# A second mixture product split into two parts of the tokens: gathers, products and output stores interleaved, and four logits banks

## The chip, the cores and the metric

The kernel runs on one NeuronCore of one Trainium2 chip. The metric is device time in microseconds (us) for one launch. Five engines work in parallel and meet only at semaphores: TensorE (PE; its weight loads are listed apart as PEld), VectorE (DVE), ScalarE (ACT), GpSimd (POOL) and SyncE (SP). Transfers issued by SP and ACT, and the indirect ones issued by POOL, run on the core's 16 DMA engines.

## The reference

Images and text of 32 batches become 2176 tokens of 192 features, pass one attention layer, and then a mixture of matrices, which is what the change is about:

```python
w_fk, _ = topk_sparsify(softmax(logits_fk), 4)       # 128 weights a token, 4 not zero
w_rk, _ = topk_sparsify(softmax(logits_rk), 4)
all_h   = einsum('bsd,ndr->bsnr', x, f_know)         # 128 matrices of 192 x 128
h       = einsum('bsnr,bsn->bsr', all_h, w_fk)
all_out = einsum('bsr,nrd->bsnd', h, r_know)         # 128 matrices of 128 x 192
out     = einsum('bsnd,bsn->bsd', all_out, w_rk)     # and the residual is added
```

Each token needs four of 128 first matrices and four of 128 second ones, so the kernel sorts 8704 token copies by matrix, twice.

## The kernel before

The tokens form 17 tiles of 128 (`NT = 17`; below, "tile i" is such a token tile). Everything after attention runs in six stages, one after the other, each engine's stream being written out by hand; nothing but program order and semaphores sets the order.

**Routing.** For each tile, SP loads the rows, DVE and POOL make the statistics, ACT normalises (`t_norm`), PE turns the tile (L1050), multiplies by the routing weights (`t_query`, L1058), and by the embeddings into a logits bank (`t_logits`, L1066). DVE takes the eight largest logits (L1337), their indices (L1345) and marks the first four (L1353); POOL makes a one-hot of the marks (`t_hot`, L628); ACT exponentiates (`t_exped`, L827 and L830). PE counts, for each token and matrix, how many earlier tokens chose that matrix (`t_position`): the last row of the running count `place` in float32 (L1074) plus two bf16 products (L1075, L1078), all in one bank, which ACT copies out to `place` (L836) before the next. There are two logits banks (2 and 5), so the logits of tile i+1 wait until ACT has exponentiated those of tile i-1.

**Tables and slots.** From the counts the kernel works out how many 128-row slot tiles each matrix needs. Every matrix has one ("main") slot tile, and 68 more ("spill") are dealt out to the matrices with more than 128 rows: `TILES` is 196, in 49 groups of four. `find_slots(i)` on DVE then finds the eight row numbers of each token of tile i, four for each of the two products, and POOL scatters each token row to four rows of `slots_x` (L644).

**First product.** For each slot tile: rows in (POOL queue), two transposes and two products on PE (L1121, L1130), a copy of the transposed tile on DVE (L1447), the result copied out by ACT (L860) and stored to `slots_h`.

**First gathers and spreads.** POOL gathers four rows of `slots_h` for each token (`fetch`, L652), DVE adds them up by weight (`sum_back`, L1467 and L1470), POOL scatters the sum to four rows of `slots_g` (`spread_hidden`, L659). SP meanwhile loads the 128 second matrices to SBUF (`r_all`).

**Second product.** The same over 49 groups of `slots_g`, one transpose and one product of 192 columns for a slot tile, into `slots_y`. The matrices of the 32 main groups are in `r_all`; those of the 17 spill groups are loaded by SP from HBM, picked by numbers that it reads from `tile_e` (`load_spill`, L425 and L429).

**Second gathers.** POOL gathers four rows of `slots_y` for each token, DVE adds them and the residual (L1479), SP stores the output.

## Time and profile before

| | us |
|---|---|
| median of three runs (1304.79 to 1317.88) | 1306.42 |
| the profiled execution's own time | 1308.85 |
| its span, from the first to the last instruction | 1307.2 |
| images, text and attention | 0 to 527 |
| routing and tables | 527 to 633 |
| slots and scatter | 633 to 736 |
| first product | 736 to 905 |
| first gathers and spreads | 905 to 1081 |
| second product | 1083 to 1211 |
| second gathers, sums, stores | 1211 to 1307 |

Over the whole span PE is busy 58%, DVE 57%, POOL 44% and ACT 26% of the time, and no engine is busy all through: each stage has a limit of its own, so the stages have to be read one by one.

### The profile page before, as it was taken

The page shows a single profiled execution, that of the slowest core. Times are in us where ns is not written, and L with a number is a line of the kernel's source. Part 1 is how long each engine was busy: PE and PEld are TensorE (multiplying, and loading weights), DVE is VectorE, ACT ScalarE, POOL GpSimd, SP SyncE. Part 2 cuts the span into 40 slices and gives each one's busy share as a digit, 9 for nine tenths or more (in the row PEclk, how much of TensorE's full clock was granted, in tenths as well). Part 3 has the DMA queues.
Part 4 walks back from the last instruction along what each step waited for, and adds up shares of the span by engine and source line. Part 5 has one row for each costly group of instructions (what it writes and reads, how often), then busy time and mean ns, then how long its engine had stood idle before and what let it go on. Part 6 is the DMA issues. An engine that isn't in the chain of part 4 may idle for free.

```text
span 1307.2 us, 23716 instructions
## 1 busy us (share of the span) xinstructions
PE 752.4 (58%) x5467; PEld 684.8 (52%) x5467; DVE 750.8 (57%) x4632; ACT 336.1 (26%) x1109; POOL 574.6 (44%) x827
## 2 busy tenths in 40 slices
PE   4789988989898997556100389885000006986000
PEld 4788878888888885344100388884000005875000
DVE  1399999999999996333756455442211103643333
ACT  0234334334334332355000133232000003543000
POOL 3245445444444442233366411112777772220775
PEclk9778878787787555566555699997555557999555
DMA  5123222333222220100311499998821115998343
GB/s 181 31 98 117 83 101 84 112 117 132 104 82 83 84 85 7 32 19 4 81 67 66 140 325 330 322 297 309 332 61 52 50 52 172 337 327 302 109 118 87
DMA packets 86160, 179.60 MB, mean 137 GB/s; under 512 B 14481, under 2 KB 48977, under 8 KB 85937
## 3 DMA queue, kind: packets, MB, share of 16 engines
q1 hardware_dynamic: 52848, 91.29, 20.9%
q0 software_dynamic: 19104, 55.21, 13.6%
q10 hardware_dynamic: 14112, 32.12, 6.6%
q14 instruction: 71, 0.57, 0.2%
q8 instruction: 25, 0.41, 0.1%
HBM read 98.18 MB, written 80.38 MB: 137 GB/s over the span
## 4 chain that ended last, share of the span: by engine, by line
DVE 31%; PE 22%; issue 17%; POOL 15%; DMA 8%; SPq 4%; another core or an unknown queue 2%; ACT 1%; DVEq 0%; POOLq 0%; ACTq 0%
DVE work L1222 12%; POOL early L652 9%; DVE top L1216 9%; PE bank L1130 7%; POOL slots_g L659 4%; PE bank L1121 4%; DVE s_hit L1414 3%; SPq L429 2%; DMA early<-in_f_know 2%; DMA early<-slots_g 2%; PE bank L1066 1%; PE bank L892 1%; PE bank L951 1%; POOL slots_x L644 1%
## 5 line engine op out<-in xcount | busy, mean ns | idle before, releaser
L1121 PE MATMUL bank<-ident,early 128*96 128x128 f32 (+1 forms) x588 | 136.0, 287 | 327.6 <-DMA early<-slots_g 185.5
L1121 PEld LDWEIGHTS bank<-ident,early 128*96 128x96 f32 (+1 forms) x588 | 83.9, 162 | 338.8 <-issue 313.1
L1447 DVE COPY m_xT<-bank 96x256 f32<-96x256 f32 (+1 forms) x392 | 139.2, 356 | 174.0 <-PE bank L1121 129.5
L860 ACT ACTIVATE m_y<-bank 128x128 f32<-128x128 f32 (+1 forms) x392 | 108.7, 304 | 473.0 <-PE bank L1130 275.0
L1222 DVE MATCH_REPLACE8 work<-top,work 102x68 f32<-102x68 f32 x1024 | 204.7, 212 | 0.0
L1130 PE MATMUL bank<-early,m_xT 96*128 96x128 f32 (+1 forms) x920 | 156.4, 291 | 0.0
L1216 DVE MAX8 top<-work 102x8 f32<-102x68 f32 x1024 | 145.4, 213 | 3.2 <-ACT tru L739 1.9
L1130 PEld LDWEIGHTS bank<-early,m_xT 96*128 96x128 f32 (+1 forms) x920 | 127.9, 197 | 2.2 <-issue 0.2
L1467 DVE TENSOR_SCALAR g_sum<-early,weights 128x128 f32<-128x128 f32 (+1 forms) x34 | 11.4, 334 | 195.3 <-DMA early<-slots_h,s_all 142.3
L892 PE MATMUL bank<-xa,early 128*96 128x144 f32 x512 | 103.5, 356 | 18.0 <-DVE early L1240 16.9
L892 PEld LDWEIGHTS bank<-xa,early 128*96 128x96 f32 x512 | 93.3, 205 | 19.4 <-issue 16.9
L644 POOL DMA_INDIRECT slots_x<-xn_all,s_all x68 | 67.9, 998 | 43.0 <-DVE s_all L1427 23.5
L973 PE MATMUL bank<-v,pT 68*68 68x17 f32 x768 | 75.5, 249 | 15.0 <-ACT pT L764 15.0
L973 PEld LDWEIGHTS bank<-v,pT 68*68 68x68 f32 x768 | 73.7, 195 | 17.5 <-ACT pT L764 17.5
L592 POOL TENSOR_TENSOR sc<-work,tru 102x544 f32<-102x544 f32 x32 | 42.7, 1333 | 90.5 <-ACT work L777 90.4
L652 POOL DMA_INDIRECT early<-slots_h,s_all x68 | 65.2, 959 | 39.0 <-issue 20.4
L667 POOL DMA_DIRECT2D early<-slots_x x49 | 26.5, 541 | 125.6 <-PE bank L1121 123.9
L652 POOL DMA_INDIRECT early<-slots_y,s_all x68 | 65.5, 964 | 34.8 <-issue 20.4
L1222 DVE MATCH_VALUE_LOAD work<-top,work 102x8 f32 x1024 | 80.2, 78 | 0.0
L659 POOL DMA_INDIRECT slots_g<-g_sum,s_all x68 | 66.5, 978 | 20.7 <-issue 20.7
L540 POOL TENSOR_TENSOR qbd<-qk,head_mask 96x408 f32<-96x408 f32 x64 | 54.3, 868 | 28.8 <-ACT qk L726 28.8
L667 POOL DMA_DIRECT2D early<-slots_g x49 | 26.4, 541 | 91.8 <-PE bank L1121 86.4
(169 smaller groups left out, 1564.3 us busy)
## 6 DMA issues: line engine op xcount, KB each, us to landing
slots_x<-zero SPq DMA_DIRECT2D x28, 672.0 KB, 4.0
early<-slots_x POOLq DMA_DIRECT2D x49, 384.0 KB
slots_y<-m_y ACTq DMA_DIRECT2D x49, 384.0 KB, 4.5
slots_g<-zero SPq DMA_DIRECT2D x28, 448.0 KB, 4.9
slots_h<-m_y ACTq DMA_DIRECT2D x49, 256.0 KB, 6.2
early<-slots_g POOLq DMA_DIRECT2D x49, 256.0 KB
early<-in_f_know SPq DMA_DIRECT2D x32, 384.0 KB, 6.3
r_all<-in_r_know SPq DMA_DIRECT2D x16, 768.0 KB
```

Source lines behind the costliest of these rows:

```text
L540: last = nc.gpsimd.tensor_tensor(qbd[:, g], qk[:, par, g, :].unsqueeze(1).to_broadcast([HALF, HH, S]), head_mask[:].unsqueeze(2).to_broadc ...
L644: nc.gpsimd.indirect_dma_start(slots_x, bass.IndirectOffsetOnAxis(s_all[:, 0, i, k:k + 1], 0), xn_all[:, i, :], None).then_inc(sem[f"sent{ ...
L652: nc.gpsimd.indirect_dma_start(g_in[:, i % DEPTH, k, 0:width], None, src, bass.IndirectOffsetOnAxis(s_all[:, r - 1, i, k:k + 1], 0)).then_ ...
L659: nc.gpsimd.indirect_dma_start(slots_g, bass.IndirectOffsetOnAxis(s_all[:, 1, i, k:k + 1], 0), g_sum[:, i % DEPTH, 0:R], None).then_inc(se ...
L860: nc.scalar.activation(buf[:, d, t, :], bank[2 + t][:, 0:width], ACT.Copy).then_inc(sem[f"m_done{r}"], 1)
L892: nc.tensor.matmul(half, wa[:, 4 * a + c, e * HALF:(e + 1) * HALF], xa[:, :, a:a + 2 * GRID - 1:2, c:c + 2 * GRID - 1:2], start=(a == 0 an ...
L973: last = nc.tensor.matmul(ps_pt[0:S, head * (HD + 1):(head + 1) * (HD + 1)], pT[:, g, h * S:(h + 1) * S], v[:, par, head, :], start=True, ...
L1121: last = nc.tensor.transpose(turn_bank[t][0:rows, c * P:(c + 1) * P], (m_x if r == 0 else m_h)[:, d, t, c:halves * rows:halves], ident[:])
L1130: last = nc.tensor.matmul(bank[2 + t][:, 0:width], m_xT[0:rows, t, c * P:(c + 1) * P], matrix, start=(c == 0), stop=(c == halves - 1))
L1216: last = nc.vector.max(top8[:, c, :], work[:, par, c, :])
L1222: last = nc.vector.match_replace(work[:, par, c, :], top8[:, c, :], work[:, par, c, :], TAKEN)
L1447: nc.vector.tensor_copy(m_xT[0:rows, t, 0:halves * P], turn_bank[t][0:rows, 0:halves * P]).then_inc(sem[f"m_xt{r}"], 1)
```

## The change

The 17 token tiles are split into part 0 (tiles 0 to 6) and part 1 (tiles 7 to 16), for the second product alone. Each part has its own `slots_g` and `slots_y` and its own tables, with half slot tiles of 64 rows: 128 main and 56 spill halves in part 0, 128 and 80 in part 1. Two halves share one 128-row tile, so the parts have 23 and 26 groups, again 49 together; in each part 16 groups are main. A main tile takes two products with 64 weight columns each, one into partitions 0 to 63 of the bank and one into 64 to 127 (`m_halves`). A spill tile takes two products with 128 weight columns each, half of them zeros, added in the bank. All second matrices now come from `r_all`: PE itself reads the numbers of the spill matrices, eight a group.

The order of the work changes with it. POOL still gathers and spreads all 17 tiles, the spread now one tile behind the gather instead of two. As soon as the seven tiles of part 0 are spread, its product starts, and DVE puts the copies of that product between the sums of tiles 7 to 16 (`beside`). When tile 16 is spread, the product of part 1 starts, and DVE puts its copies between the output sums of tiles 0 to 6, whose gathers wait for part 0's stores. The outputs of tiles 7 to 16 come last. The row loads of the second product move from the POOL queue to SP, where those of part 1 stand between the output stores. The copies of the second product on DVE, its copies and stores on ACT, and its products on PE are written out in full, without loops.

In the routing there are four logits banks; the running count is kept as a bf16 sum of one-hots on POOL (`t_seen`) and enters by one bf16 product in place of a float32 and a bf16 one, into two banks in turn; the four chosen logits of all tiles are exponentiated at once after the loop; PE turns tile i+2 ahead of the logits of tile i+1. `find_slots` is split by product: the four numbers for the first one are found ahead of the scatter, the four for the second one beside the first gathers.

```diff
 SLOTS = TILES * P
+HALVED = P // 2
+PARTS = ((0, 7), (7, NT))
+SPILLS = (SPILL,) + tuple((end - first) * P * K4 // HALVED for first, end in PARTS)
+SPILL_AT = (0, SPILLS[0], SPILLS[0] + SPILLS[1])
+PART_ROWS = ((NE + SPILLS[1]) * HALVED, (NE + SPILLS[2]) * HALVED)
 PT = HEADS * (HD + 1)
 FIRST, LAST = 4, 24
...
+PART_GROUPS = (PART_ROWS[0] // (GROUP * P), PART_ROWS[1] // (GROUP * P))
+PART_MAIN = NE * HALVED // (GROUP * P)
+FIRST_GROUP = (0, PART_GROUPS[0])
...
         def logits_of(i):
 
-            return bank[2 if i % 2 == 0 else 5][:, 0:2 * NE].rearrange("p (r n) -> p r n", r=2)
+            return bank[(2, 5, 6, 7)[i % 4]][:, 0:2 * NE].rearrange("p (r n) -> p r n", r=2)
...
+            def store_out(i):
                 sp.wait_ge(sem["summed2"], i + 1)
                 sp.dma_start(out_rows[i * P:(i + 1) * P, :], g_sum[:, i % DEPTH, :]).then_inc(sem[f"out_done{i % DEPTH}"], 16)
                 if i + 2 < NT:
                     load_res(i + 2)
+
+            def load_sums(g, n):
+
+                j = FIRST_GROUP[g] + n
+                d = j % DEPTH
+                if j >= DEPTH:
+                    sp.wait_ge(sem["m_turn1"], (j - DEPTH + 1) * GROUP)
+                rows = slots_g[g][n * GROUP * P:(n + 1) * GROUP * P, :]
+                sp.dma_start(m_h[:, d], rows.rearrange("(p t) d -> p t d", p=P)).then_inc(sem[f"h_in{d}"], 16)
+
+            load_res(0)
+            load_res(1)
+            for g, (first, end) in enumerate(PARTS):
+                sp.wait_ge(sem["summed1"], end)
+                for d in range(DEPTH):
+                    sp.wait_ge(sem[f"spread{d}"], 16 * K4 * in_turn(d, end))
+                for n in range(DEPTH):
+                    load_sums(g, n)
+                stored = 0
+                for n in range(PART_GROUPS[g]):
+                    if n + DEPTH < PART_GROUPS[g]:
+                        load_sums(g, n + DEPTH)
+                    while g == 1 and (stored + 1) * PART_GROUPS[g] <= (n + 1) * PARTS[0][1]:
+                        store_out(stored)
+                        stored += 1
...
             def t_one_hot(i):
 
+                if i >= 2:
+                    pool.wait_ge(sem["t_pos"], i - 1)
+                if i >= 1:
+                    pool.wait_ge(sem["t_hot"], i)
+                    if i == PARTS[1][0]:
+
+                        nc.gpsimd.tensor_tensor(seen_before[:], t_seen[:, (i - 1) % 2, 1], t_hot[:, (i - 1) % 3, 1], ALU.add)
+                        nc.gpsimd.memset(t_seen[:, i % 2, 1], 0.0)
+                        nc.gpsimd.tensor_tensor(t_seen[:, i % 2, 0], t_seen[:, (i - 1) % 2, 0], t_hot[:, (i - 1) % 3, 0], ALU.add).then_inc(sem["t_seen"], 1)
+                    else:
+                        nc.gpsimd.tensor_tensor(t_seen[:, i % 2], t_seen[:, (i - 1) % 2], t_hot[:, (i - 1) % 3], ALU.add).then_inc(sem["t_seen"], 1)
                 pool.wait_ge(sem["t_marked"], i + 1)
-                if i >= 3:
-                    pool.wait_ge(sem["t_pos"], i - 1)
...
                 fetch(1, i, slots_h, R)
-                if i >= DEPTH - 2:
-                    spread_hidden(i - DEPTH + 2)
-            for i in range(NT - DEPTH + 2, NT):
-                spread_hidden(i)
...
+            for g, (first, end) in enumerate(PARTS):
+                for d in range(DEPTH):
+                    pool.wait_ge(sem[f"m_out{d}"], 16 * (in_turn(d, GROUPS) + in_turn(d, FIRST_GROUP[g] + PART_GROUPS[g])))
+                for i in range(first, end):
+                    fetch(2, i, slots_y[part_of(i)], D)
...
             def t_logits(i):
                 pe.wait_ge(sem["t_qd"], i + 1)
-                if i >= 2:
-                    pe.wait_ge(sem["t_exped"], i - 1)
-                    pe.wait_ge(sem["t_marked"], i - 1)
+                if i >= 4:
+                    pe.wait_ge(sem["t_exped"], i - 3)
+                    pe.wait_ge(sem["t_marked"], i - 3)
                 nc.tensor.matmul(logits_of(i).rearrange("p r n -> p (r n)"), t_q[:], emb_t[:], start=True, stop=True).then_inc(sem["t_logit"], 1)
 
             def t_position(i):
 
+                at = bank[3 + i % 2][:, 0:2 * NE]
                 if i < NT:
                     pe.wait_ge(sem["t_hot"], i + 1)
+                if i >= 2:
+                    pe.wait_ge(sem["t_placed"], i - 1)
+                if i == NT:
+                    nc.tensor.matmul(bank[3 + NT % 2][:, 2 * NE:3 * NE], ones_b[:], seen_before[:], start=True, stop=True)
                 if i >= 1:
-                    pe.wait_ge(sem["t_placed"], i)
-                    nc.tensor.matmul(bank[3][:, 0:2 * NE], last_f[:], place[:, i - 1].rearrange("p r n -> p (r n)"), start=True, stop=False)
-                    last = nc.tensor.matmul(bank[3][:, 0:2 * NE], last_b[:], t_hot[:, (i - 1) % 3].rearrange("p r n -> p (r n)"),
-                                            start=False, stop=(i == NT))
+                    pe.wait_ge(sem["t_seen"], i)
+                    last = nc.tensor.matmul(at, ones_b[:], t_seen[:, i % 2].rearrange("p r n -> p (r n)"), start=True, stop=(i == NT))
                 if i < NT:
-                    last = nc.tensor.matmul(bank[3][:, 0:2 * NE], upper_b[:], t_hot[:, i % 3].rearrange("p r n -> p (r n)"),
-                                            start=(i == 0), stop=True)
+                    last = nc.tensor.matmul(at, upper_b[:], t_hot[:, i % 3].rearrange("p r n -> p (r n)"), start=(i == 0), stop=True)
                 last.then_inc(sem["t_pos"], 1)
...
+            def turn_second(j, t):
+                d = j % DEPTH
+                if t == 0:
+                    pe.wait_ge(sem[f"h_in{d}"], 16 * (j // DEPTH + 1))
+                if j >= 1:
+                    pe.wait_ge(sem["m_xt1"], (j - 1) * GROUP + t + 1)
+                nc.tensor.transpose(turn_bank[t][:, 0:P], m_h[:, d, t, :], ident[:]).then_inc(sem["m_turn1"], 1)
+
+            def multiply_second(j, t, matrices, spill):
+
+                pe.wait_ge(sem["m_xt1"], j * GROUP + t + 1)
+                if j >= 1:
+                    pe.wait_ge(sem["m_done1"], (j - 1) * GROUP + t + 1)
+                for h, matrix in enumerate(matrices):
+                    if spill:
+                        last = nc.tensor.matmul(bank[2 + t][:, 0:D], m_xT[:, t, h * P:(h + 1) * P], matrix, start=(h == 0), stop=(h == 1))
+                    else:
+                        last = nc.tensor.matmul(bank[2 + t][h * HALVED:(h + 1) * HALVED, 0:D], m_halves[:, t, h, :], matrix, start=True, stop=True)
+                last.then_inc(sem["m_mm1"], 1)
+
+            def second_product(g, j, matrices, spill):
+                stop = FIRST_GROUP[g] + PART_GROUPS[g]
+                for t in range(0, GROUP, AHEAD):
+                    for ahead in range(t + AHEAD, t + 2 * AHEAD):
+                        if ahead < GROUP:
+                            turn_second(j, ahead)
+                        elif j + 1 < stop:
+                            turn_second(j + 1, ahead - GROUP)
+                    for now in range(t, t + AHEAD):
+                        multiply_second(j, now, matrices[2 * now:2 * now + 2], spill)
+
+            pe.wait_ge(sem["r_in"], 16 * (NE // R_CHUNK))
...
+                    turn_second(FIRST_GROUP[g], t)
+                for jj in range(PART_GROUPS[g]):
+                    if jj < PART_MAIN:
+                        matrices = [r_all[:, jj * 2 * GROUP + e, :] for e in range(2 * GROUP)]
+                    else:
+                        at = SPILL_AT[1 + g] + (jj - PART_MAIN) * 2 * GROUP
+                        numbers = nc.values_load_multi_w_load_instructions(
+                            tile_e[0:1, at:at + 2 * GROUP], engines=[mybir.EngineType.PE], min_val=0, max_val=NE - 1,
+                            skip_runtime_bounds_check_because="tile_e is a count of matrices, cut off at NE - 1")[1]
+                        matrices = [r_all[:, bass.ds(e, 1), :].squeeze(1) for e in numbers]
+                    second_product(g, FIRST_GROUP[g] + jj, matrices, jj >= PART_MAIN)
...
+            def turned_second(j):
+
+                for t in range(GROUP):
+                    dve.wait_ge(sem["m_turn1"], j * GROUP + t + 1)
+                    if j >= 1:
+                        dve.wait_ge(sem["m_mm1"], (j - 1) * GROUP + t + 1)
+                    nc.vector.tensor_copy(m_halves[:, t], turn_bank[t][:, 0:P].rearrange("p (h s) -> p h s", h=2)).then_inc(sem["m_xt1"], 1)
...
+            def first_sums(i):
+
+                find_slots(1, i)
                 sum_back(1, i, R)
-            turned_tiles(1, P, 1)
-            for i in range(NT):
+
+            def beside(g, tiles, step):
+
+                done = 0
+                for n in range(PART_GROUPS[g]):
+                    turned_second(FIRST_GROUP[g] + n)
+                    while done < len(tiles) and (done + 1) * PART_GROUPS[g] <= (n + 1) * len(tiles):
+                        step(tiles[done])
+                        done += 1
+                assert done == len(tiles)
+
+            def output(i):
                 sum_back(2, i, D)
+
+            for i in range(*PARTS[0]):
+                first_sums(i)
+            beside(0, range(*PARTS[1]), first_sums)
+            beside(1, range(*PARTS[0]), output)
+            for i in range(*PARTS[1]):
+                output(i)
...```

In the routing, PE's order for one tile was this (`ident` is the identity matrix, `emb_t` the embeddings, `w_rt` the routing weights):

```order
L1066 MATMUL bank<-emb_t,t_q 128x256
L1050 MATMUL bank<-ident,xn_all 96x128 x2
L1074 MATMUL bank<-place,last_f 128x256
L1075 MATMUL bank<-t_hot,last_b 128x256
L1078 MATMUL bank<-t_hot,upper_b 128x256
L1058 MATMUL bank<-t_xT,w_rt 128x128 x2
```

and the changed kernel has this for one tile at the same place of PE:

```order
L1088 MATMUL bank<-ident,xn_all 96x128 x2
L1104 MATMUL bank<-emb_t,t_q 128x256
L1117 MATMUL bank<-t_seen,ones_b 128x256
L1119 MATMUL bank<-t_hot,upper_b 128x256
L1096 MATMUL bank<-t_xT,w_rt 128x128 x2
```

The transposes moved ahead of the logits, and the float32 product with `place` is gone.

On DVE, the end of the last first-product sum was followed by all copies of the second product, in a loop:

```order
L1467 TENSOR_SCALAR g_sum<-early,weights 128x128
L1470 SCALAR_TENSOR_TENSOR g_sum<-early,weights,g_sum 128x128 x3
L1447 COPY m_xT<-bank 128x128 x4
L1450 UNCONDITIONAL_BRANCH
```

and in the changed kernel DVE goes from the sum of tile 6 into this, where `L1543` are the copies of part 0's groups and the rest is the slot search and the sum of tile 7:

```order
L1563 SCALAR_TENSOR_TENSOR g_sum<-early,weights,g_sum 128x128 x3
L1543 COPY m_xT<-bank 128x2x64 x12
L1485 SCALAR_TENSOR_TENSOR s_over<-place,base 128x128
L1487 TENSOR_TENSOR s_at<-s_over,place 128x128
L1490 SCALAR_TENSOR_TENSOR s_hit,s_f<-iota_e,idf,s_at 128x128 x4
L1494 SCALAR_TENSOR_TENSOR s_i<-idf,s_f 128x4
...
L1503 ISA s_all<-s_i 128x8
L1560 TENSOR_SCALAR g_sum<-early,weights 128x128
L1563 SCALAR_TENSOR_TENSOR g_sum<-early,weights,g_sum 128x128 x3
L1543 COPY m_xT<-bank 128x2x64 x8
```

So three groups are copied ahead of the sum of tile 7, and two or three ahead of each later one.

On PE, a spill group of the second product in the changed kernel reads its eight numbers in one load and sets an address (`ISA`) ahead of each product:

```order
L1225 TENSOR_LOAD tile_e
L1191 MATMUL bank<-ident,m_h 128x128 x2
L1200 ISA
L1200 MATMUL bank<-r_all,m_xT 128x192
L1200 ISA
L1200 MATMUL bank<-r_all,m_xT 128x192
```

Before, such loads stood on SP, ahead of a DMA for each matrix.

## Rows read from the trace of the kernel before

**Rows 1.** Windows by stage: busy time by engine, granted clock, DMA share, GB/s

```profile
905.00:1086.00 181.00, 2.78 (x10) 2.27 (x11) 24.02 (x72) 0.38 (x2) 134.02 (x141) 0.50 0.37 128
...
1094.00:1212.00 118.00, 95.27 (x570) 82.45 (x570) 55.28 (x191) 54.20 (x193) 24.66 (x45) 0.95 0.91 307
1212.00:1307.00 95.00, 0.00 (x0) 0.00 (x0) 33.88 (x85) 0.00 (x0) 64.53 (x67) 0.50 0.38 104
```

**Rows 2.** Chain that ended last, routing: start us, us, what

```profile
533.99 1.22 PE bank L1066 x2
...
552.38 1.78 issue
554.15 1.19 PE bank L1066 x2
...
556.62 0.21 PE bank L1075
...
557.05 0.87 PE bank L1058 x4
557.94 0.38 ACT t_q L819
...
620.48 0.68 PE bank L1066 x2
```

**Rows 3.** The same chain: the first tile's statistics, the last tile's marks

```profile
529.27 0.20 POOL t_mv L617
...
530.22 0.28 POOL t_mv L621
...
621.19 0.51 DVE t_top L1337 x2
...
623.11 0.86 POOL t_hot L628
```

**Rows 4.** Timeline of POOL, scatter: the first and last of three waits

```profile
670.18 1.04 POOL L644 DMA_INDIRECT slots_x<-xn_all,s_all  x1 [1.18 <-DVE s_all L1427]
...
714.18 0.96 POOL L644 DMA_INDIRECT slots_x<-xn_all,s_all  x1 [4.47 <-DVE s_all L1427]
```

**Rows 5.** Chain that ended last, slot search: two tiles one after the other

```profile
646.08 2.27 DVE s_hit L1414 x16
650.14 2.27 DVE s_hit L1414 x16
```

**Rows 6.** Costliest groups of the page, POOL: gathers and spreads

```profile
L652 POOL DMA_INDIRECT early<-slots_h,s_all x68 | 65.2, 959 | 39.0 <-issue 20.4
...
L659 POOL DMA_INDIRECT slots_g<-g_sum,s_all x68 | 66.5, 978 | 20.7 <-issue 20.7
```

**Rows 7.** Timeline from the last sum to the second product

```profile
1064.98 1.13 DVE L1470 SCALAR_TENSOR_TENSOR g_sum<-early,weights,g_sum 128x128 f32<-128x128 f32 x3
...
1079.89 2.22 POOL L667 DMA_DIRECT2D early<-slots_g  x4 [1.56 <-DMA slots_g<-g_sum,s_all]
1083.22 0.87 PE L1121 MATMUL bank<-ident,early 128*128 128x128 f32 x3 [183.40 <-DMA early<-slots_g]
```

**Rows 8.** Chain that ended last, second product: one product at each clock

```profile
1096.76 0.64 PE bank L1130 x2
...
1102.09 0.33 PE bank L1130 x2
...
1102.53 0.33 PE bank L1130 x2
```

**Rows 9.** Costliest groups of the page: weight loads of the products

```profile
L1130 PEld LDWEIGHTS bank<-early,m_xT 96*128 96x128 f32 (+1 forms) x920 | 127.9, 197 | 2.2 <-issue 0.2
```

**Rows 10.** DMA issues of the page: KB each, us to landing

```profile
slots_y<-m_y ACTq DMA_DIRECT2D x49, 384.0 KB, 4.5
```

**Rows 11.** Timeline: the first of the second gathers

```profile
1210.97 1.00 POOL L652 DMA_INDIRECT early<-slots_y,s_all  x1 [14.41 <-DMA slots_y<-m_y]
```

**Rows 12.** Line L425 on SP's queue: duration ns min/median/max

```profile
L425 SPq TENSOR_LOAD <-tile_e x34: 293/304/1763, 831.6 to 1198.1; - x34
```

404 lines of the change are left out of this document (200 added, 204 removed).

## The prediction

> **What bounds the kernel now.** I read the stages first, since no engine is busy throughout. The windows by stage [rows 1] list, after the length, the busy time of PE, PEld, DVE, ACT and POOL with counts, then clock, DMA share and GB/s. In the first gathers POOL works 134 of 181 us and PE 2.8; in the second gathers POOL works 64.5 of 95 us and PE not at all; in the second product PE works 95 of 118 us, the DMA engines are at 0.91, and POOL does little. So POOL and PE take turns, and a stage's end is the next one's start. POOL's price is in the page's groups [rows 6]: a gather is 959 ns and a spread 978 ns, each with 0.30 us of issue behind it (20.4 and 20.7 us over 68), so 1.26 and 1.28 us; four gathers for one token tile are 5.04 us, four spreads 5.13, both 10.17. 136 of them are 172.5 us: the gather stage is POOL from end to end.
>
> Then the chain of waits for the routing [rows 2, 3]. Logits of the first tile start at 533.99 and of the last at 620.48: 86.5 us for 16 steps, 5.41 a step. In each step PE waits 1.78 us just ahead of the logits (552.38), though the query that they read is ready: that is the wait for the bank that ACT still exponentiates. The timeline of the scatter [rows 4] shows POOL waiting three times for DVE's slot search, 1.18 us in the first and 4.47 in the last, 9.5 together.
>
> **Routing.** Four banks take the wait for the exponentials out of the loop, so I look for what comes late next. Logits to one-hot: the largest logits are found by 621.70, the one-hot starts at 623.11 and takes 0.86. But POOL now adds the previous one-hot to the running sum ahead of it, and POOL's statistics of a later tile come first, 529.27 to 530.50, 1.23 us, and cannot start before DVE has taken the peaks. The add has no row; the nearest is the one-hot itself, the same 128 x 256 on the same engine, 0.86, and I take that; it would be 0 if it ran wholly in POOL's idle time. The path from one logits product to the next but one: logits 1.19, peaks and last statistics step 0.7, statistics 1.23, add 0.86, one-hot 0.86, gaps 0.35 (estimate, from the hundredths between these rows), two bf16 products 0.42, query 0.87, ACT 0.38, gaps 0.15: 7.0 us for two steps, 3.5 a step. 16 x (5.41 - 3.5) = **-30**. Bounds: 2.9 a step without the add and with the warm logits of 0.68 (-40), and no change at all (0).
>
> **Tables and scatter.** A third count, a third product and a few short steps, all on the path: +2.5, an estimate from short steps of 0.20 and 0.28 us [rows 3] and from half of a 1.19 logits product; bounds 1 and 5. The slot search for one product has half the hits. A tile took 4.06 us (646.08 to 650.14) with 2.27 of hits [rows 5]; halved, 1.14 less, and 0.3 less for the two halved arrays ahead: 2.6. POOL needs 5.04 a tile, so DVE gets ahead by 2.4 us a tile and covers stalls such as the 4.47 one: the three waits go, less their 0.3 of issue, -8.6, and the first slots come 1.4 earlier. **-10**; bounds -4 and -11.
>
> The first product is not touched: 0. The other half of the search (2.6 us a tile) now stands on DVE beside POOL's 10.17 a tile, hidden there; uncovered, it is charged where it shows, below.
>
> **From the first gather to the end**, 402 us before (905 to 1307.2). I count from the first gather.
> - POOL's eight gathers and seven spreads until tile 6 is spread: 8 x 5.04 + 7 x 5.13 = 76.2.
> - From POOL's last spread to PE's first transpose: 1083.22 less 1078.33 (1079.89 less the 1.56 idle ahead of it) [rows 7], 4.9, landing and row load. SP loads now; I keep it. At 81.1.
> - The copies of three groups stand on DVE ahead of the slot search and sum of tile 7, and POOL's next spread waits for that sum. A tile of the product is a transpose and two products: at the full clock 0.44 from one product to the next (1102.09 to 1102.53), 0.33 of it the product [rows 8], so 0.44 + 0.33 = 0.77 a tile, 3.06 a group. The first products at 1.2 GHz take 0.64. Two groups with such a start, and the third's transposes, are 9.6; search and sum 2.6 + 0.3 + 1.13 = 4.0, rounded to 4.3 with gaps. At 95: POOL has by then gathered tile 8 and stood 14 us.
> - Ten spreads and eight gathers left: 91.6, at 186.6. Is POOL the limit? PE and DVE must do 2.3 groups between two sums: 7.0 us of PE, and about 2.4 us in which PE has used up its transposed tiles while DVE searches and sums: 9.4 against 10.17. Yes, by 0.8 us a tile.
> - Landing and row load again, 4.9: at 191.5.
> - Part 1: 26 x 3.06 = 79.7; the start at half the clock 2.5 (estimate: eight products of 0.64 instead of 0.33); a register load for ten spill groups, 0.3 us in the median and 1.76 at worst on SP [rows 12], 3.5; and 8 for DVE and ACT code that is now written out in full (a choice between 0 and 20: two waits as long as the 4.47 us that DVE cost POOL in the scatter [rows 4], where its code is written out too). 93.7, at 285. Its rows and stores, 640 KB a group, need 2.1 us at 307 GB/s: less than PE. Seven gathers of part 0 (35 us) and seven sums lie beside it.
> - Copy and store of the last group, 0.3 + 4.5 [rows 10]: at 290.
> - Ten token tiles: 40 x 1.26 = 50.4, and the tail. Before, 1210.97 [rows 11] to 1307.2 were 96.2 for 68 gathers, 85.7 of it gathers: tail 10.5. End at **351**, 51 earlier.
>
> Sum: -30 + 2.5 - 10 - 51 = -88.5. The profiled execution took 1308.85 (span 1307.2 and 1.65 around it), so 1220; it lay 2.4 above the median of the runs shown, which gives **1218**.
>
> **A rule against a row.** In the rows a product of 0.33 starts when the one before it ends, none beside another [rows 8], and so I add the two halves. TensorEngine Tiling (Array Packing) in the Trainium skill, section Tiling Modes, says that different tiles can load weights and multiply in parallel; the two 64-column halves of a main tile are such tiles, no run here shows them yet, and by that rule my main tiles are too dear. The same section says that a change of tiling mode drains the engine, and between whole-array transposes and halves there are four changes a group, so by that they are too cheap. What each would do here, from rows:
>
> **Rivals.**
> - *Halves side by side.* Main tiles cost 0.44, so a main group is held by its 640 KB, 2.1 us, instead of 3.06: 16 x 0.96 = 15 less in part 1; part 0 stays with POOL. 1203. For it: the halves share no weight columns and no output partitions. Against: no row.
> - *Halves with bare weight loads.* The mean weight load is 0.2 us [rows 9], hidden now behind products. If each change between transposes and halves leaves one bare, a main group costs 0.8 more, if all half loads stand bare, 1.6 more: 13 to 26 in part 1. In part 0, 13 main groups after the third: 10 to 21, less 7 of slack; with a clock that sags in the gaps a few more. +16 to +42, middle 1247.
> - *The routing does not shrink* (POOL's add is slow, or another bank wait takes over): 1218 + 30 = 1248. Against: POOL's sum of work in a step, 1.23 + 0.86 + 0.86 and gaps, is 3.2.
> - *Slower: PE at 1.2 GHz all through.* If the pauses while DVE searches and sums keep PE's clock down, a tile costs twice 0.11 and 2 x 0.64, 1.5, and a group 6.0. Part 1: 26 x 2.94 = 76 more; the 20 groups of part 0 after the third: 59 more, less 7 of slack. 1218 + 128 = 1346. It decides against the change from 5.15 us a group on: 46 x 2.09 less 7 eats the 89. Against: the stage before granted 0.95 with its pauses [rows 1], and in part 1 PE has no long ones.
>
> **How the numbers follow.** Forecast 0.52 (1195 to 1238 with its own bounds), halves side by side 0.2, bare loads 0.17, routing as before 0.06, slow clock 0.03, the rest (stalls of written-out code beyond 20 us) 0.02. Leaving out the slow clock, the top of the bare loads and the few best cases of the side-by-side halves (routing at 2.9 as well), the range is 1188 to 1262. Differences within 1% cannot be told from none here. Faster by over 1% is all but the slow clock and a part of the rest: 0.95; same 0.02; slower 0.03.
>
> **What would show it.** In the changed profile: routing logits 3 to 4 us apart; POOL's scatter without waits; one pause of POOL of 10 to 20 us after tile 6 is spread, and then gathers and spreads 10.2 a tile until tile 16; PE busy in gaps in part 0 and without gaps for 80 to 95 us in part 1; 40 gathers after its last store. I am wrong if POOL waits for sums again and again in part 0 (bare loads, or a low clock in that window), if part 1 is below 75 us (side by side) or above 105, or if the logits stay over 5 us apart.

## The result and the profile after

The change makes the kernel faster, by 37 us and not by 88: 1272.63 us (median of ten runs, 1267.71 to 1279.09) against 1309.81, ratio 0.9724, 95% interval 0.9691 to 0.9756. The forecast of 1218 and its range up to 1262 missed. The profiled execution took 1270.17 us, 50 more than the 1220 of the prediction's sum.

Two places make up the 50. The first gather starts at 879.4 instead of 905.4, 26.0 us earlier where 37.5 were counted. And from there on, in us after the first gather:

| mark | predicted | measured |
|---|---|---|
| part 0's first transposes | 81.1 | 89.1 |
| part 1's first transposes | 191.5 | 238.7 |
| first of the last 40 gathers | 290 | 331.2 |
| end | 351 | 389.1 |

The routing first. PE's logits in the timeline of the changed kernel (start us, us, engine, line, operation), which answer to [rows 2]:

```profile
533.59 1.22 PE L1104 MATMUL bank<-emb_t,t_q 128*128 128x256 f32 x2
...
555.07 1.22 PE L1104 MATMUL bank<-emb_t,t_q 128*128 128x256 f32 x2
559.41 1.22 PE L1104 MATMUL bank<-emb_t,t_q 128*128 128x256 f32 x2
...
601.47 1.22 PE L1104 MATMUL bank<-emb_t,t_q 128*128 128x256 f32 x2 [0.46 <-ACT t_q L849]
```

They stand 4.34 us apart in most steps, 67.9 us in all against 86.5: 18.6 less, where 30 were counted. What lies between two of them stands in the chain of waits of the same kernel (start us, us, what):

```profile
560.89 0.28 DVE top L1406
561.17 0.09 DVE t_mv L1400
...
561.33 0.20 POOL t_mv L642
...
561.60 0.57 POOL t_mv L644
...
562.27 0.28 POOL t_mv L646
...
562.63 0.56 ACT xn_all L836
...
563.23 0.66 PE bank L1088 x2
563.89 1.10 PE bank L1104 x2
```

The marks, the one-hot and the running sum, on which the prediction built its 7.0 us for two steps, are not in it. The loop is another. DVE finds the largest logits (L1406) and aggregates the statistics of a later tile only behind them (L1400); POOL (three steps) and ACT (L836) normalise that tile's rows; PE transposes them (L1088), and PE's next logits (L1104) stand behind those transposes. Tables, scatter and first product together give 7.4 us, as the counted 2.5 - 10 did.

Now the second product beside the gathers. The windows of the four stages behind the first gather (columns as in [rows 1]):

```profile
879.00:969.00 90.00, 0.48 (x3) 0.51 (x4) 24.56 (x124) 0.00 (x0) 62.08 (x64) 0.50 0.49 183
969.00:1118.00 149.00, 83.10 (x459) 54.72 (x457) 59.77 (x292) 29.23 (x92) 73.13 (x77) 0.68 0.43 134
1118.00:1211.00 93.00, 73.68 (x520) 53.32 (x520) 37.57 (x139) 32.47 (x104) 23.97 (x26) 0.92 0.72 222
1211.00:1268.50 57.50, 0.00 (x0) 0.00 (x0) 19.39 (x50) 0.00 (x0) 38.10 (x40) 0.50 0.35 100
```

In the second, with part 0 beside the gathers, neither POOL (73 of 149 us) nor PE (83) nor DVE (60) is busy throughout: POOL is not the limit. The page's groups say whom it waits for, ahead of the spreads and in the scatter:

```profile
L696 POOL DMA_INDIRECT slots_g<-g_sum,s_all x68 | 66.8, 983 | 81.8 <-DVE g_sum L1563 50.4 <-issue 31.4
...
L681 POOL DMA_INDIRECT slots_x<-xn_all,s_all x68 | 65.8, 967 | 38.0 <-issue 20.1
```

50.4 us of waits for sums, in eight waits, where [rows 6] has none. Two of them, 8.9 us, lie ahead of part 0; the other six, 41.4 us, lie in the second window and are about the 39 us by which that window is too long. The one pause of 14 us that the prediction counted is there besides, 12.1 us, put under issue. DVE is late because it stands idle itself. Its timeline, first ahead of part 0 and then in it (in brackets the idle time ahead and what ended it):

```profile
931.68 0.35 DVE L1490 SCALAR_TENSOR_TENSOR s_hit<-iota_e,idf,s_at 128x128 f32<-128x128 f32 x1
932.24 0.08 DVE L1490 DVE_READ_ACCUMULATOR s_hit<-iota_e,idf,s_at 128x1 f32 x1 [0.21 <-issue]
942.06 0.16 DVE L1494 SCALAR_TENSOR_TENSOR s_i<-idf,s_f 128x4 int32<-128x4 f32 x1 [9.73 <-remote]
943.46 0.17 DVE L1497 TENSOR_SCALAR s_i<-s_i 128x4 int32<-128x4 int32 x1 [1.24 <-DVE s_i L1494]
...
993.55 0.49 DVE L1543 COPY m_xT<-bank 128x128 f32<-128x128 f32 x2 [5.66 <-remote]
1004.14 0.89 DVE L1543 COPY m_xT<-bank 128x128 f32<-128x128 f32 x4 [10.09 <-remote]
```

L1494 waits for nothing but DVE's own hits, done at 932.32, and starts 9.7 us later; the releaser is given as unknown ("remote"). The four copies at 1004.14 wait for transposes that PE had ended at 996.1, 8 us before; the sum of a tile stands behind them, and POOL's next spread behind that sum. In part 0 alone DVE stands idle for 44.5 us ahead of its copies in eight such waits. They are 6% of the chain that ended last, where before they were 2%:

```profile
DVE 35%; PE 29%; issue 14%; POOL 9%; another core or an unknown queue 6%; DMA 5%; ACT 1%; SPq 1%; DVEq 1%; POOLq 0%; ACTq 0%
```

They all come from the scatter on, and all while POOL issues indirect DMAs.

The granted clock of the second window, 0.68 on average between the two levels of 0.5 (1.2 GHz) and 1, is low too, and that was a sign that the prediction had named. After a stop PE's eight records for the halves of a pair of tiles take 1.55 us, and 0.87 once the clock is up. But PE stood idle for 66 of the 149 us, so the clock is the smaller part.

### The profile page after: what moved, and what is told of

Read it like the earlier page. It is cut to its first block, busy times and chain, and to the rows that moved or that the text cites. A ratio compares the mean times of both kernels' runs of the same rounds, so it can differ in the third digit from the quotient of the medians.

```text
span 1268.5 us, 23743 instructions
## 1 busy us (share of the span) xinstructions
PE 804.4 (63%) x5829; PEld 701.3 (55%) x5829; DVE 761.1 (60%) x4775; ACT 330.4 (26%) x1042; POOL 557.0 (44%) x795
## 4 chain that ended last, share of the span: by engine, by line
DVE 35%; PE 29%; issue 14%; POOL 9%; another core or an unknown queue 6%; DMA 5%; ACT 1%; SPq 1%; DVEq 1%; POOLq 0%; ACTq 0%
DVE work L1294 12%; DVE top L1288 9%; PE bank L1168 6%; PE bank L1202 4%; POOL early L689 3%; PE bank L1160 3%; PE bank L1200 3%; DVE s_hit L1490 2%; POOL slots_x L681 2%; PE bank L1191 2%; PE bank L930 2%; DVE g_sum L1563 1%; PE bank L989 1%; PE bank L1104 1%
## 5 line engine op out<-in xcount | busy, mean ns | idle before, releaser
L1160 PE MATMUL bank<-ident,early 128*96 128x128 f32 x392 | 78.9, 284 | 117.9 <-DMA early<-slots_x 101.3
L1543 DVE COPY m_xT<-bank 128x128 f32<-128x128 f32 x196 | 47.5, 286 | 151.9 <-remote 54.8
L1526 DVE COPY m_xT<-bank 96x256 f32<-96x256 f32 x196 | 82.3, 421 | 84.4 <-PE bank L1160 82.1
L908 ACT ACTIVATE m_y<-bank 128x192 f32<-128x192 f32 x196 | 61.7, 331 | 271.6 <-PE bank L1202 160.1
L1160 PEld LDWEIGHTS bank<-ident,early 128*96 128x96 f32 x392 | 55.2, 170 | 122.7 <-issue 116.7
L1168 PE MATMUL bank<-early,m_xT 96*128 96x128 f32 x784 | 122.5, 280 | 0.0
L1191 PE MATMUL bank<-ident,m_h 128*128 128x128 f32 x196 | 46.8, 328 | 106.3 <-DMA m_h<-slots_g 106.2
L886 ACT ACTIVATE m_y<-bank 128x128 f32<-128x128 f32 x196 | 53.5, 277 | 212.5 <-PE bank L1168 210.2
L1168 PEld LDWEIGHTS bank<-early,m_xT 96*128 96x128 f32 x784 | 105.6, 196 | 0.3 <-DVE m_xT L1526 0.2
L1202 PE MATMUL bank<-r_all,m_xT 128*64 128x192 f32 x512 | 69.6, 400 | 54.2 <-DVE m_xT L1543 30.6
L696 POOL DMA_INDIRECT slots_g<-g_sum,s_all x68 | 66.8, 983 | 81.8 <-DVE g_sum L1563 50.4
L689 POOL DMA_INDIRECT early<-slots_y,s_all x68 | 65.1, 957 | 82.1 <-DMA slots_y<-m_y 40.8
L1191 PEld LDWEIGHTS bank<-ident,m_h 128*128 128x128 f32 x196 | 24.7, 158 | 130.5 <-issue 115.2
L689 POOL DMA_INDIRECT early<-slots_h,s_all x68 | 65.4, 961 | 39.7 <-issue 20.4
L681 POOL DMA_INDIRECT slots_x<-xn_all,s_all x68 | 65.8, 967 | 38.0 <-issue 20.1
L617 POOL TENSOR_TENSOR sc<-work,tru 102x544 f32<-102x544 f32 x32 | 42.7, 1333 | 89.9 <-ACT work L807 89.7
## 6 DMA issues: line engine op xcount, KB each, us to landing
early<-slots_x POOLq DMA_DIRECT2D x49, 384.0 KB, 6.6
slots_y<-m_y ACTq DMA_DIRECT2D x49, 384.0 KB
early<-in_f_know SPq DMA_DIRECT2D x32, 384.0 KB, 6.4
```

What stands on the lines that cost most here:

```text
L681: nc.gpsimd.indirect_dma_start(slots_x, bass.IndirectOffsetOnAxis(s_all[:, 0, i, k:k + 1], 0), xn_all[:, i, :], None).then_inc(sem[f"sent{ ...
L689: nc.gpsimd.indirect_dma_start(g_in[:, i % DEPTH, k, 0:width], None, src, bass.IndirectOffsetOnAxis(s_all[:, r - 1, i, k:k + 1], 0)).then_ ...
L696: nc.gpsimd.indirect_dma_start(slots_g[part_of(i)], bass.IndirectOffsetOnAxis(s_all[:, 1, i, k:k + 1], 0), g_sum[:, i % DEPTH, 0:R], None) ...
L1160: last = nc.tensor.transpose(turn_bank[t][0:HALF, c * P:(c + 1) * P], m_x[:, d, t, c:D:2], ident[:])
L1168: last = nc.tensor.matmul(bank[2 + t][:, 0:R], m_xT[0:HALF, t, c * P:(c + 1) * P], m_w[0:HALF, d, t, c * R:(c + 1) * R], start=(c == 0), s ...
L1191: nc.tensor.transpose(turn_bank[t][:, 0:P], m_h[:, d, t, :], ident[:]).then_inc(sem["m_turn1"], 1)
```

## The experiments

Below, an engine is "held" when its instructions, or the signals that they send, come late though all that they wait for is done. **Theory A**: POOL's indirect DMAs, issued back to back, hold the other engines. **Theory B**: DVE's and PE's code, written out in full, is fetched too late. **Theory C**: the traffic of the transfers does it. Times are medians; the kernel before ran at 1303 to 1310 beside them.

### What the late stretches need

*Plain rows.* Every indirect DMA from the first gather on becomes a plain one of the same size on POOL, and other rows are summed.

```diff
-    nc.gpsimd.indirect_dma_start(g_in[:, i % DEPTH, k, 0:width], None, src, ...)
+    nc.gpsimd.dma_start(g_in[:, i % DEPTH, k, 0:width], src[at:at + P, :])...
```

> The first and second gathers and the spreads take rows in order by plain DMAs from POOL instead of indirect ones (so the rows summed are not those that were chosen); bytes, signals and code of DVE and PE stay. Theory A (needs indirect DMAs): no DVE or PE wait of over 1 us on late signals from the first gather on; DVE's and PE's waits beside part 0 that no named releaser explains fall from about 79 us on the chain to below 20; total 1100 to 1180. Theory B (code) and theory C (DMA traffic as such): stretches with such waits remain in part 0, at similar length.

1140.55 us, one run; part 0 takes 103 us from its first transposes to those of part 1, not 149. DVE's copies in the list of waits (us, times, longest) lose their 54.8 us from an unknown releaser, and keep only waits for the transposes:

```profile
DVE m_xT L1543 <- PE bank L1191: 82.2, 68, 7.7
...
DVE s_i L1494 <- remote: 13.5, 4, 7.9
```

The second row is left from the scatter, which stayed indirect. With the same DVE and PE code and the same bytes, B and C fall. The plain DMAs don't come more seldom: in part 0 eight for a token tile come 0.53 us apart, with pauses of 3.4 to 7.8 us between the tiles, some 9 us a tile where eight indirect ones take 10.2. So the indirect form is needed.

*No overlap.* DVE copies part 0 only behind all 17 sums.

```diff
-            for i in range(*PARTS[0]):
+            for i in range(NT):
                 first_sums(i)
-            beside(0, range(*PARTS[1]), first_sums)
+            beside(0, (), first_sums)
```

> DVE does the copies of part 0 only after the sums of all 17 tiles, so part 0's product no longer runs beside first gathers. Theory A: POOL's waits in the first gathers fall to the one slow stretch that the slot search makes (below 12 us), all 17 spreads end about 190 us after the first gather instead of 235, part 0 then takes 65 to 75 us and part 1 about 85: total 1295 to 1310. Theory B: the code is the same, so part 0 keeps pauses of 3 to 10 us and takes over 100 us: total 1330 to 1350.

1290.9 us (ratio to before 0.9881, 0.9842 to 0.992), 4 below A's range. Part 0 by itself is about as short as A said: from 1078 to 1143, behind the last spread, PE is busy 64.85 of 65 us at a granted clock of 1.00. Waits for sums are still 23.3 us, more than A's 12: the slot search beside the gathers pays by itself. Against the changed kernel's 0.9724, the overlap of part 0 is worth some 20 us.

*Memsets without signals* beside the first seven tiles.

```diff
             for i in range(*PARTS[0]):
                 first_sums(i)
+                for n in range(40):
+                    nc.vector.memset(fill[:, i * 40 + n:i * 40 + n + 1], 0.0)
```

> Beside the first seven tiles' gathers DVE gets 40 more short instructions per tile (one-column memsets that wait for nothing and signal nothing), 280 in all, about 20 us in the seven tiles. If the number of DVE instructions (their fetch, theory B, or their mere rate beside POOL's) makes the slow stretches, the stretch of 916 to 947 comes earlier and a second one appears before the first transposes of part 0, and the total grows by 8 us or more. Theory A by signals alone: the memsets change nothing there but their own time, which POOL's 10 us a tile hides; total 1268 to 1276.

1287.4 us, one run; POOL's waits for sums 57.8. The memsets themselves are held:

```profile
922.17 0.09 DVE L1596 MEMSET fill<- 128x1 f32 x4 [1.34 <-issue]
923.57 0.06 DVE L1596 MEMSET fill<- 128x1 f32 x1 [1.31 <-issue]
```

So not only signals come late: instructions that neither wait nor signal do too. DVE's memsets come one to five at a time, 0.7 or 1.4 us apart.

*The same in the kernel before*, which had no late stretch in its first gathers, once on DVE and once on ACT (there 30 `nc.scalar.activation` copies of one column a tile):

```diff
                 sum_back(1, i, R)
+                for n in range(40):
+                    nc.vector.memset(fill[:, i * 40 + n:i * 40 + n + 1], 0.0)
```

> The kernel before, with 40 one-column memsets on DVE behind each sum of the first gathers (they wait for nothing and signal nothing; DVE is idle there for 8 of 10 us). The kernel before has no late signal in this stage. Theory A: memsets soon stand 0.7 us or a multiple of it apart, sums come late, and POOL, which never waited for a sum here, waits for 40 us or more in all: 1340 to 1420. If only signals or only PE's instructions count, the memsets take under 2 us a tile and the time stays at 1300 to 1312.

1317.2 us, one run, below A's range though late stretches did appear: POOL waits 25.3 us for sums. A was right in kind and too dear in size.

> The kernel before, with 30 one-column copies on ACT per token tile of the first gathers, where ACT is idle, without signals; DVE's sums are as they were. If the limit is shared by the engines, DVE's sums come late though DVE has no more to do than before, POOL waits for them, and the time grows by 10 us or more. If each engine has its own limit, ACT's copies are spaced out at most, DVE's four steps of a sum stay 0.4 us apart, and the time stays at 1300 to 1312.

1341.6 us, one run, above the 1300 to 1312 that a limit for each engine by itself was to give, yet not by a shared limit: POOL does not wait for a sum, and its last spread ends 172.5 us after the first gather. ACT alone is held, one copy of 0.20 us per 1.4 us, until 17 us behind POOL's last spread (1080.0), and the second product waits for ACT. ACT's timeline:

```profile
1002.95 0.20 ACT L879 ACTIVATE fill<-eps_col 128x1 f32<-128x1 f32 x1 [1.19 <-issue]
1004.35 0.20 ACT L879 ACTIVATE fill<-eps_col 128x1 f32<-128x1 f32 x1 [1.20 <-issue]
...
1097.46 29.13 ACT L879 ACTIVATE fill<-eps_col 128x1 f32<-128x1 f32 x311 [0.49 <-issue]
```

Each engine is held by itself. With four instructions in 10 us, DVE showed nothing of it in this stage of the kernel before.

### What sets the pace

Two variants of the run on ACT: `g_in[0:64]` and `g_sum[0:64]` with 64 offsets each, and a memset of 1,024 columns on POOL ahead of each DMA.

> The kernel before with the 30 one-column copies on ACT per tile, and the first gathers and spreads move the rows of 64 partitions instead of 128 (the other half is left out); the number of indirect DMAs is the same. If the number of rows sets the pace, ACT's copies come about 0.7 us apart instead of 1.40, or are not held at all. If the number of indirect DMAs or POOL's being busy with them does, they stay 1.40 us apart as long as POOL issues one every 1.26 us.

> The kernel before with the 30 one-column copies on ACT per tile, and a memset of 1,024 columns on POOL ahead of each indirect DMA of the first gathers and spreads, so that these come 2 us or more apart instead of 1.26. If it is the rate of indirect DMAs that uses up what the other engines need, ACT's copies run freely (0.1 to 0.2 us apart) in most of the stage, and 510 of them are done before POOL's last spread. If any indirect DMA in flight holds the others, the copies stay 0.7 to 1.4 us apart.

1336.0 and 1437.0 us, one run each. 100 us in the middle of the gathers, by windows, ACT being the fourth pair; with all rows, then with half:

```profile
960.00:1060.00 100.00, 0.00 (x0) 0.00 (x0) 13.83 (x40) 14.60 (x72) 75.92 (x79) 0.50 0.18 55
```

```profile
960.00:1060.00 100.00, 0.00 (x0) 0.00 (x0) 13.49 (x40) 14.60 (x72) 74.73 (x83) 0.50 0.12 30
```

72 copies in both, 1.39 us each: the rows don't count. With the DMAs 2.2 us apart the copies run in one go, and wait only for the next sum:

```profile
1047.16 2.90 ACT L890 ACTIVATE fill<-eps_col 128x1 f32<-128x1 f32 x30 [13.42 <-DVE g_sum L1485]
1067.43 2.91 ACT L890 ACTIVATE fill<-eps_col 128x1 f32<-128x1 f32 x30 [17.37 <-DVE g_sum L1485]
```

So it is the rate of the indirect DMAs.

### What PE loses

*The slot search moved* from the gathers into the first product, whole behind every third group, and then one instruction behind each copy.

```diff
-            with dve.Fori(1, GROUPS - DEPTH + 1, DEPTH) as j:
-                ...
+            for j in range(GROUPS):
+                turned_first(j, search if j >= 1 else ())
```

> The second slot search of every tile (about 14 DVE instructions, seven of them waiting for DVE's own signal) moves from beside the first gathers into the first product, whose copies are then written out in full too. Theory A (signals of DVE and PE come late, in steps of 0.7 us, while POOL issues indirect DMAs back to back and the other engines have many instructions beside them): the slow stretch at 916 to 947 goes, the first transposes of part 0 come about 81 us after the first gather instead of 88, POOL's waits for sums fall from 50 us to about 20 to 30, total 1240 to 1255. Theory B (DVE code written in full is fetched too late): the number of DVE instructions is larger than before, so POOL's waits stay at 40 to 60 us and the total at 1270 to 1285.

> The second slot search stands in the first product one instruction at a time, one behind each copy, instead of a whole search of about 2.9 us at once (which made that product 15 us longer). Theory A, now: beside POOL's back-to-back indirect DMAs the other engines' instructions are let through only one per 0.7 us once more than a certain number of them have come, so what counts is the number of instructions beside them. The first product is then as long as in the changed kernel (167 to 172 us), and the rest as with the early search (first gather to first transposes 82 us): total 1243 to 1255. Theory B (code written in full): no gain against the changed kernel, 1268 to 1285.

1265.5 (0.967, 0.9611 to 0.9729) and 1256.0 us (0.9616, 0.9565 to 0.9667), 10 and 1 us above A's ranges and below B's. Part 0 starts 82 us after the first gather in both, and POOL's waits for sums fall to 28.5 and 28.6 us. The whole searches made the first product 15 us longer, which A had not counted, the fine ones 1. More code in full, and faster: against B again.

*Pairs of tiles* (the edit below), *whole tiles in part 0*, and *copies on ACT*:

```diff
-                for t in range(GROUP):
-                    ...
-                    nc.vector.tensor_copy(m_halves[:, t], turn_bank[t][:, 0:P]...)
+                for p in range(2):
+                    ...
+                    nc.vector.tensor_copy(m_halves[:, 2 * p:2 * p + 2], turn_bank[2 * (j % 2) + p][:, 0:2 * P]...)
```

> In addition the second product goes by pairs of tiles: two transposes in one PSUM bank, one copy of 128x256 by DVE, one eviction of 128x384 by ACT, banks alternating by group. That is 2 copies and 2 evictions a group instead of 4 and 4, and 4 signals of PE instead of 8; the products are the same. Theory A: part 0 beside the first gathers is faster, POOL's waits for sums fall by a third to a half against the kernel with the fine search alone, part 1 is at most 3 us shorter: 1225 to 1243. If PE's own matmuls and weight loads are what fills the limit, the pairs bring under 5 us.

1250.8 us (0.9548, 0.9491 to 0.9604), above the first range and, by the medians, 5 us better than without the pairs, a gain that the intervals don't tell from none; the waits for sums fall from 28.6 to 24.1 only.

> The main tiles of part 0 are multiplied whole by the first half's matrix, one product of 128 columns instead of two of 64 (so the second halves of these tiles get the wrong matrix). Signals, waits, copies and evictions stay the same. Theory A with the limit on PE's instructions: 16 groups with 16 to 20 PE instructions fewer each beside POOL, so POOL's waits for sums fall from 50 us to 25 to 38 and the total to 1245 to 1260. If the number of signals or of waits sets the loss, the total stays at 1266 to 1276, since the shorter products lie beside POOL anyway.

1261.1 us, one run, 1 us above the first range, with waits for sums of 37.2 as that theory said: 11 us less than the changed kernel. That speaks for PE's number of instructions, though the edit also takes work off PE.

> The kernel with the fine search and the pairs, and the copies of the turned rows on ACT instead of DVE, so that no sum stands behind a copy that waits for PE. Theory A with a limit for each engine by itself: DVE has only 4 instructions a tile beside the gathers, POOL's waits for sums fall below 15 us and the last spread ends 180 to 188 us after the first gather instead of 207; but PE, with no pause of POOL, goes through less of part 0 meanwhile, and part 0 ends 20 us or more after the last spread: total within 10 us of the kernel with the pairs, 1240 to 1256. If the queueing of the sums behind the copies is the loss, part 0 ends within 12 us of the last spread: total 1222 to 1236.

1297.1 us (0.9883, 0.9827 to 0.994), outside both. POOL's side came out as A said and better, 2.1 us of waits for sums and the last spread 175 us after the first gather. But part 0 then ended 78 us behind it. Two windows of 28 us beside POOL:

```profile
1009.00:1037.00 28.00, 2.17 (x10) 1.05 (x10) 4.09 (x12) 0.87 (x2) 21.46 (x22) 0.50 0.22 61
1037.00:1065.00 28.00, 2.17 (x10) 1.05 (x10) 2.74 (x8) 0.87 (x2) 17.34 (x18) 0.50 0.19 59
```

Ten matmuls and ten weight loads, one pair of tiles, in 28.0 us; undisturbed, PE does a pair in 1.17 us (its rows stand behind the points on the prediction, below). On average that is 1.40 us for each of the 20, the pace of ACT's copies above. But PE's instructions don't come 1.40 us apart. The timelines of PE and ACT in the first window:

```profile
1009.74 1.55 PE L1222 MATMUL bank<-r_all,m_xT 128*64 128x192 f32 x8 [26.55 <-issue]
1011.22 0.69 PE L1206 MATMUL bank<-ident,m_h 128*128 128x128 f32 x2
...
1031.01 0.49 ACT L922 ACTIVATE m_y<-bank 128x384 f32<-128x384 f32 x1 [21.32 <-remote]
```

PE runs the pair in one go. Its products end at 1011.29, and ACT, which waits for them and has had two instructions in 28 us, starts 19.7 us later. So here what comes late is PE's signal. In the changed kernel's part 0 PE got more done than that; it is most likely that it owed this to POOL's pauses, and that the pauses were the loss.

### The spacing, and the fastest version

A memset on POOL of some columns ahead of the indirect DMAs that lie beside the second product: alone on the changed kernel, and on the version with the fine search, pairs and the swap of the statistics below.

```diff
+            def space(beside):
+                if beside:
+                    nc.gpsimd.memset(gap[:], 0.0).then_inc(sem["pool_steps"], 1)
+                    gaps[0] += 1
+                    pool.wait_ge(sem["pool_steps"], gaps[0])
```

> The changed kernel with nothing else than the memset of 256 columns ahead of POOL's indirect DMAs beside the second product (1.57 us apart instead of 1.26). If the late instructions are the cause of what the prediction missed from the first gather on, most of POOL's 50 us of waits for sums goes (those of the slot search at 916 to 947, ahead of part 0, stay), against 72 x 0.31 = 22 us of spacing up to the last spread: the total falls by 12 to 25 us to 1247 to 1260. If the pauses have another cause, the spacing is added and the total is 1280 to 1300.

1242.3 us (0.9462, 0.942 to 0.9504), 30 less than the changed kernel, 5 below the range that was given. Its timeline of POOL, and its groups of spreads and memsets:

```profile
999.76 0.99 POOL L707 DMA_INDIRECT slots_g<-g_sum,s_all  x1 [0.28 <-POOL gap L689]
1000.75 0.33 POOL L689 MEMSET gap<- 128x256 f32 x1
1001.36 0.97 POOL L707 DMA_INDIRECT slots_g<-g_sum,s_all  x1 [0.28 <-POOL gap L689]
```

```profile
L707 POOL DMA_INDIRECT slots_g<-g_sum,s_all x68 | 67.2, 988 | 29.7 <-issue 10.8 <-POOL gap L689 10.5 <-DVE g_sum L1574 8.4
...
L689 POOL MEMSET gap<- 128x256 f32 x104 | 33.9, 326 | 13.6 <-DVE g_sum L1574 9.9 <-DVE g_sum L1583 3.6
```

The DMAs now come 1.6 us apart. Waits for the first sums (L1574) fall from 62.5, with the one under issue, to 18.3: 8.4 in the slot search ahead of part 0, and 9.9 ahead of a memset, the one pause that the prediction expected. Of the 54.8 us that DVE's copies lost by an unknown releaser nothing is left. From the first gather to the end it takes 360.6 us, spacing included, where 351 were predicted: part 0 takes 133.5 us instead of 149.6 and part 1 80.6 instead of 92.5. The clock is the smaller part of that: it is 0.74 in part 0 instead of 0.68, and PE is busy 78 us instead of 83. That the held engines are the loss in this stage is shown by this run.

*The swap*, for the routing:

```diff
+                if i + 3 < NT:
+                    t_aggregate(i + 3)
                 if 0 <= i + 1 < NT:
                     t_peaks(i + 1)
-                if i + 3 < NT:
-                    t_aggregate(i + 3)
```

> In the routing DVE aggregates the statistics of tile i+3 before it looks for the largest logits of tile i+1, not behind them. In the changed kernel logits stand 4.34 us apart, and the chain of waits there goes logits, largest logits, aggregate, three steps of POOL, normalised rows by ACT, transposes, next logits. If that loop sets the pace, the swap breaks it: logits 3.4 to 3.8 us apart, 16 x 0.5 to 0.9 = 8 to 14 us less, total 1258 to 1266. If POOL's running sum and one-hot set the pace, logits stay 4.2 us or more apart and the total at 1268 to 1278.

1259.6 us (0.9594, 0.9538 to 0.9651), 13.0 less. Logits from 535.23 to 585.86, 3.16 a step:

```profile
535.23 1.22 PE L1104 MATMUL bank<-emb_t,t_q 128*128 128x256 f32 x2
...
585.86 1.18 PE L1104 MATMUL bank<-emb_t,t_q 128*128 128x256 f32 x2 [0.46 <-ACT t_q L849]
```

> Fine search, pairs and the swapped statistics together. If the three are independent, the gain of the swap (8 to 14 us, first theory of the run with the swap alone) is taken off the kernel with the pairs: 1236 to 1244. If the routing does not move, 1248 to 1256.

> The fine search, pairs and swapped statistics, with a memset of 256 columns on POOL (about 0.24 us) ahead of each indirect DMA that lies beside the second product (the gathers and spreads of tiles 8 to 16 and the second gathers of tiles 0 to 6), so that these come about 1.5 us apart instead of 1.26. If that rate already leaves the other engines free, PE needs about 70 us for part 0 within 108 us of POOL, POOL's waits for sums beside part 0 go, the last spread comes 5 to 10 us earlier: total 1222 to 1234 against 1240. If the limit still holds at 1.5 us, POOL's pauses stay and 17 us of memsets come on top: 1242 to 1258.

> The same with 640 columns (about 0.6 us), 1.85 us apart. Between the 1.26 us that hold the engines and the 2.20 us that left ACT free, this is the middle. POOL's own time beside part 0 is then 133 us, its pauses now are 24 us on 91: if the engines are free, the total is 12 to 20 us over that with 256 columns working, 1238 to 1254, with no late signal in the stage; if they are held here too, over 1260.

> The version with 1220 us, with a memset of 32 columns instead of 256, about 1.35 us apart. If the engines are free at this rate too, POOL saves 72 x 0.2 = 14 us up to the last spread and the total is 1206 to 1216; if they are held as at 1.26 us, POOL's pauses come back and the total is 1235 to 1250; between the two if they are held in part.

The four results. That with 256 columns is 1.5 us below its range, that with 32 between its two, the others lie inside:

| version | us | ratio to before (95%) | POOL's waits for first sums, us |
|---|---|---|---|
| the three edits | 1239.8 | 0.9471 (0.9407 to 0.9535) | 41.3, 15.2 of it under issue |
| with 32 columns, 1.4 us apart | 1229.9 | 0.937 (0.934 to 0.9401) | 34.3 |
| with 256 columns, 1.6 us apart | 1220.5 | 0.9339 (0.9303 to 0.9375) | 15.0 |
| with 640 columns, 1.9 us apart | 1248.8 | 0.9562 (0.9534 to 0.959) | 12.8 |

At 1.4 us the engines are still held in part, and POOL pauses some 6 us at a time; at 1.6 us the one pause ahead of tile 7's spread is left, 12.7 us; at 1.9 POOL only loses time. 1220.5 us is the fastest version.

## Why the prediction was wrong, point by point

- **What bounds it** (PE and POOL in turn): right for the kernel before. Two sums are slightly off (17 x 10.17 are 172.9, 4 x 0.77 are 3.08), which changes nothing.
- **Routing, -30**: failed at "the path from one logits product to the next but one", 7.0 us for two steps. The loop that set the pace, 4.34 us, goes from the next tiles' statistics on through ACT's normalising and PE's transposes (0.56 and 0.66 us), which that path left out. This cost 11.4 us. With the swap that takes the loop away the logits are 3.16 apart on average, near POOL's own sum of 3.2 that stood under the third rival.
- **Tables and scatter, -7.5**: the sum came out at -7.4, the mechanism did not. Of the three waits of POOL for DVE, 9.5 us together, that were to go, one of 5.9 us was left; DVE's halved search ran ahead and was then held. That the rest made up for it is luck.
- **First gather to part 0, 81.1**: 89.1, 8 us more. "Hidden there" for the second slot search failed: POOL waits 8.9 us for sums there, and with the search elsewhere part 0 starts at 82.
- **Part 0, "Is POOL the limit?", answered "Yes, by 0.8 us a tile"**: this failed, and it is the large part, 39 of the 47 us by which part 1 starts late. The 9.4 us of PE and DVE a tile took durations of instructions as if nothing beside them held the engines; in the run, DVE stood idle there for 44.5 us ahead of its copies, by no named releaser, and POOL waited 41.4 us for sums. The sign was there. In the first wait of [rows 4] POOL waited for a DVE that had itself stood idle, 3.92 and 1.54 us, with no named releaser, as its timeline in the kernel before shows (below). The prediction took the waits of [rows 4] for stalls of written-out code, counted 8 us of them in part 1, and none in part 0.
- **Part 1, 98.5 with its stores**: 92.5. Two errors cancel in part, by luck. A main group is 2.34 us and not 3.06, as the halves run side by side (below); and PE and DVE are held there too, beside the seven gathers of part 0. With those gathers spaced, part 1 takes 80.6, so this cost some 12 us, more than the 8 put down to code.
- **Rivals**: the halves side by side, given 0.2, is what the rows show. It did not decide the time, since in part 0 PE was held and not busy. The sign that was named for bare loads or a low clock, POOL waiting for sums again and again in part 0, did come, by a cause that stood under neither; the clock was low, 0.68, but not what set the time. That back-to-back indirect DMAs hold the other engines was not among the rivals.

DVE's timeline in the kernel before, ahead of the first wait of [rows 4]:

```profile
666.41 0.17 DVE L1418 SCALAR_TENSOR_TENSOR s_i<-idf,s_f 128x8 int32<-128x8 f32 x1 [3.92 <-remote]
...
668.51 0.17 DVE L1425 CUSTOM_DVE_ANT_0 s_i<-s_i 128x16 uint16<-128x16 uint16 x1 [1.54 <-remote]
```

PE's timeline in part 1 of the changed kernel, a pair of main tiles every 1.17 us:

```profile
1161.15 0.87 PE L1202 MATMUL bank<-r_all,m_xT 128*64 128x192 f32 x8
1161.96 0.44 PE L1191 MATMUL bank<-ident,m_h 128*128 128x128 f32 x2
1162.32 0.87 PE L1202 MATMUL bank<-r_all,m_xT 128*64 128x192 f32 x8
1163.12 0.44 PE L1191 MATMUL bank<-ident,m_h 128*128 128x128 f32 x2
```

1.17 us for two tiles is 0.585 a tile, against 0.77 that the prediction added up from [rows 8]. The Trainium skill, TensorEngine Tiling (Array Packing), section Tiling Modes, says that different tiles can load weights and multiply in parallel. The trace agrees: the four halves of a pair of tiles take 0.8 us until the next transposes start, where four products of 0.33 one after the other would take 1.32. The cost of a change of mode, which the prediction weighed against that, does not show here: there is no gap between transposes and halves.

## What to carry to other kernels

Where a stall has no named releaser before the change, find out what it hangs on before counting work into its cover; and in a loop over engines, follow the program order of each, since the loop that remains can run through a step that is not changed.
